# Attention: one PSUM bank for the context instead of two, units ordered by query half, and a fourth bank for the scores of the maxima

## The diff under test

The context has one bank instead of two. The list of units now has the four units of the first query half first, then the eight of the second; before, they alternated by key tile. `FIRST` and `LAST` follow. So the first weighing of a half waits for the copy of the half before it out of the same bank. The bank that is freed goes to the ring of the maxima's scores, which has four banks instead of three (and `masked_scores` four slots).

```diff
--- before.py
+++ after.py
@@ -890,8 +890,8 @@
 
 
 
-    SM, ST, CTX = 0, 3, 6
-    RING = 3
+    SM, ST, CTX = 0, 4, 7
+    SRING, RING = 4, 3
     RMAX = HPG * QT
 
     spans = []
@@ -903,12 +903,8 @@
         spans.append((n, hh, qt, k0, P * qt + P - k0))
     NS = len(spans)
     HALF = NS // 2
-    units = []
-    for kt in range(QT):
-        if P * kt < BANK:
-            units.append((kt, P * kt, BANK - P * kt))
-        q0 = max(BANK, P * kt)
-        units.append((kt, q0, T - q0))
+    units = [(kt, P * kt, BANK - P * kt) for kt in range(BANK // P)]
+    units += [(kt, max(BANK, P * kt), T - max(BANK, P * kt)) for kt in range(QT)]
     NU = len(units)
     PROBS = 4
 
@@ -935,7 +931,7 @@
     MT_AT = sum(sum(exps[:n]) / sum(exps) < after_maxima for n in range(len(exps)))
     order.insert(order.index(("scores", MT_AT, 0)), ("maxima_T", 1, MT_AT))
     ST_GROUP = NF + 1
-    FIRST = {0: 0, 1: 1}
+    FIRST = {0: 0, 1: BANK // P}
     LAST = {u[1] // BANK: n for n, u in enumerate(units)}
     LOADS = len(Q_PARTS) + len(K_PARTS)
     STORES = 2 * HPG
@@ -958,7 +954,7 @@
         probs = sb("probs", [P, PROBS, HPG, BANK])
         mask = sb("mask", [P, BANK])
         ident = sb("ident_bf", [P, P], BF16)
-        unused = sb("masked_scores", [P, RING, BANK], BF16)
+        unused = sb("masked_scores", [P, SRING, BANK], BF16)
         rowmax = sb("rowmax", [P, NS])
         mparts = sb("rowmax_parts", [P, MPART, RMAX], BF16)
         mT = sb("rowmax_T", [MPART * RMAX, P], BF16)
@@ -1002,7 +998,7 @@
                              mT[:]).then_inc(m_rows, 16)
 
             def store(g):
-                sp.wait_ge(ctx_free, 2 * g + 4)
+                sp.wait_ge(ctx_free, 1 + 2 * g + 2)
                 for hh in range(HPG):
                     sp.dma_start(context[g, DH * hh:DH * hh + DH, :], out[32 * hh:32 * hh + DH, :]).then_inc(ctx_stored, 16)
                 sp.wait_ge(dn_done, CREDIT + g)
@@ -1067,7 +1063,7 @@
                 if n == 0:
                     pe.wait_ge(qk_in[slot], 16 * LOADS * loaded(g))
                 pe.wait_ge(sm_free, NS * g + n + 1)
-                nc.tensor.matmul(psum[:, SM + n % RING, 0:keys], q[0:SROWS, slot, hh, P * qt:P * qt + P],
+                nc.tensor.matmul(psum[:, SM + n % SRING, 0:keys], q[0:SROWS, slot, hh, P * qt:P * qt + P],
                                  k[0:SROWS, slot, k0:k0 + keys], start=True, stop=True).then_inc(sm_ps, 1)
 
             def maxima_T(g):
@@ -1098,7 +1094,7 @@
                 else:
                     pe.wait_ge(st_free, RING + st_index(g, filled[u]) + 1)
                 for hh in range(HPG):
-                    last = nc.tensor.matmul(psum[32 * hh:32 * hh + 2 * DH, CTX + bank, q0 % BANK:q0 % BANK + w],
+                    last = nc.tensor.matmul(psum[32 * hh:32 * hh + 2 * DH, CTX, q0 % BANK:q0 % BANK + w],
                                             v[:, slot, kt, :], probs[:, u % PROBS, hh, 0:w],
                                             start=u == FIRST[bank], stop=u == LAST[bank])
                 last.then_inc(probs_free, 1)
@@ -1125,7 +1121,7 @@
         @block.scalar
         def _(act):
             act.sem_inc(st_free, RING)
-            act.sem_inc(ctx_free, 2)
+            act.sem_inc(ctx_free, 1)
 
             def copy_maxima(g):
                 act.wait_ge(mT_ps, g + 1)
@@ -1136,7 +1132,7 @@
                 act.wait_ge(probs_free, PROBS + NU * g + LAST[bank] + 1)
                 if bank == 0:
                     act.wait_ge(ctx_stored, 16 * STORES * g)
-                nc.scalar.copy(out[:, BANK * bank:BANK * bank + BANK], psum[:, CTX + bank, :]).then_inc(ctx_free, 1)
+                nc.scalar.copy(out[:, BANK * bank:BANK * bank + BANK], psum[:, CTX, :]).then_inc(ctx_free, 1)
 
             copy_maxima(0)
             for g in range(NKV):
@@ -1157,14 +1153,14 @@
         @block.vector
         def _(dve):
             nc.vector.memset(k[SROWS:P, :, :], -1.0).then_inc(const_ready, 1)
-            dve.sem_inc(sm_free, RING)
+            dve.sem_inc(sm_free, SRING)
             dve.sem_inc(dn_done, CREDIT)
             dve.sem_inc(probs_free, PROBS)
             dve.wait_ge(const_ready, 6)
 
             def row_max(g, n):
                 column, _, _, k0, keys = spans[n]
-                scores, to = psum[:, SM + n % RING, 0:keys], rowmax[:, column:column + 1]
+                scores, to = psum[:, SM + n % SRING, 0:keys], rowmax[:, column:column + 1]
                 if n == 0 and g:
                     dve.wait_ge(m_parts, g)
                 dve.wait_ge(sm_ps, NS * g + n + 1)
@@ -1172,14 +1168,14 @@
                     nc.vector.tensor_reduce(to, scores, mybir.AxisListType.X, ALU.max).then_inc(sm_free, 1)
                 else:
                     dve.sem_inc(apart, 1)
-                    nc.vector.tensor_tensor_reduce(out=unused[:, n % RING, 0:keys], in0=scores,
+                    nc.vector.tensor_tensor_reduce(out=unused[:, n % SRING, 0:keys], in0=scores,
                                                    in1=mask[:, BANK - keys:BANK], scale=1.0, scalar=NEG, op0=ALU.add,
                                                    op1=ALU.max, accum_out=to).then_inc(sm_free, 1)
 
             def cut(g):
 
                 last = rowmax[:, 0:RMAX].rearrange("p (h t) -> p h t", h=HPG)[:, :, QT // 2:QT]
-                dve.wait_ge(sm_free, RING + NS * g + NS)
+                dve.wait_ge(sm_free, SRING + NS * g + NS)
                 nc.vector.tensor_tensor(last, last, rowmax[:, RMAX:NS].rearrange("p (h t) -> p h t", h=HPG),
                                         ALU.max).then_inc(m_step, 1)
                 dve.wait_ge(m_step, 2 * g + 1)
```

## The program it belongs to

```python
def attn(x, Wq, Wk, Wv, Wo):                  # b=2, t=1024, H=32, HKV=8, DH=16, G=4
    q = (x @ Wq.T).reshape(b, t, H, DH).transpose(0, 2, 1, 3)
    k = (x @ Wk.T).reshape(b, t, HKV, DH).transpose(0, 2, 1, 3)
    v = (x @ Wv.T).reshape(b, t, HKV, DH).transpose(0, 2, 1, 3)
    q, k = rope(q), rope(k)
    qg = q.reshape(b, HKV, G, t, DH)
    scores = jnp.einsum('bhgtd,bhkd->bhgtk', qg, k) / math.sqrt(DH)
    scores = jnp.where(causal, scores, jnp.finfo(jnp.float32).min)
    attn = jax.nn.softmax(scores, axis=-1)
    ctx = jnp.einsum('bhgtk,bhkd->bhgtd', attn, v)
    return ctx.reshape(b, H, t, DH).transpose(0, 2, 1, 3).reshape(b, t, E) @ Wo.T

x = x + 0.5 * ffn(layernorm(x))
x = x + attn(layernorm(x))
x = x + 0.5 * ffn(layernorm(x))
```

## Where the time went without the edit

| | before |
|---|---|
| median of 3 runs | 1607.47 us (1604.32 to 1608.76) |
| the profiled execution | 1601.44 us, span 1599.4 us |
| TensorE, VectorE, ScalarE, GpSimd busy, share of the span | 88%, 48%, 33%, 18% |
| attention: first and last exponential start | 643.6 and 1102.5 us |
| stretch 780 to 840 us: TensorE, VectorE, ScalarE, GpSimd busy | 57.76, 50.57, 42.47, 10.19 us of 60 |
| granted TensorE clock in that stretch | 1.00 |

### One profiled run, no edit

One profiled execution on the slowest core, in us unless ns is written; L12 is line 12 of the kernel. 1 busy time (PEld: TensorE's weight loads), 2 busy tenths in 40 slices (PEclk: granted clock), 3 DMA queues, 4 the chain that ended last, 5 costly groups with the idle time before them and its releaser, 6 DMA issues. The chain is left out here.

```text
span 1599.4 us, 19571 instructions
## 1 busy us (share of the span) xinstructions
PE 1408.8 (88%) x7017; PEld 893.0 (56%) x7017; DVE 762.9 (48%) x1953; ACT 534.1 (33%) x1005; POOL 280.0 (18%) x305
## 2 busy tenths in 40 slices
PE   4999999999766547899999999996666999999999
PEld 3787878878555431222222222221554878878787
DVE  5433222221166668788888888860342223232212
ACT  4222121111122220667767767775111111111111
POOL 1111111111124460111111111111000111111111
PEclk9999999999977775899999999998777999999999
DMA  5210102010233352242332322402962002020100
GB/s 180 71 50 31 49 0 80 1 53 1 73 78 86 83 124 31 36 61 36 50 54 37 57 46 36 66 12 61 231 163 86 1 1 79 1 79 1 53 0 27
DMA packets 95376, 90.57 MB, mean 57 GB/s; under 512 B 50496, under 2 KB 58688, under 8 KB 95280
## 3 DMA queue, kind: packets, MB, share of 16 engines
q1 hardware_dynamic: 91840, 88.97, 23.1%
q10 hardware_dynamic: 3440, 0.36, 0.2%
HBM read 62.82 MB, written 25.95 MB: 56 GB/s over the span
## 5 line engine op out<-in xcount | busy, mean ns | idle before, releaser
L1149 ACT ACTIVATE probs<-psum 128x512 f32<-128x512 f32 (+1 forms) x608 | 313.9, 579 | 134.3 <-PE psum L1085 131.8
L1070 PE MATMUL psum<-k_stack,q_stack 96*128 96x512 bf16 (+3 forms) x768 | 253.6, 349 | 50.1 <-DMA k_stack<-k_parts 28.6
L1175 DVE CUSTOM_DVE_ANT_0 masked_scores<-psum,mask 128x128 bf16<-128x128 f32 (+3 forms) x512 | 234.5, 484 | 37.1 <-PE psum L1070 30.8
L637 DVE SCALAR_TENSOR_TENSOR ffn_hid<-ffn_hid,psum 128x512 f32<-128x512 f32 (+1 forms) x88 | 60.5, 688 | 360.9 <-ACT ffn_hid L587 360.9
L493 POOL TENSOR_TENSOR ffn_hidL<-ffn_hid,ffn_hidH 128x512 fp32r<-128x512 f32 (+1 forms) x88 | 114.1, 1297 | 645.1 <-ACT ffn_hidH L593 645.1
L1085 PE MATMUL psum<-q_stack,k_stack 98*128 98x512 bf16 (+1 forms) x608 | 221.6, 373 | 5.8 <-DMA q_stack<-rowmax_T 3.1
L1070 PEld LDWEIGHTS psum<-k_stack,q_stack 96*128 96x128 bf16 x768 | 74.8, 98 | 245.8 <-DVE rowmax L1175 126.4
L1172 DVE TENSOR_REDUCE rowmax<-psum 128x1 f32<-128x512 f32 x256 | 176.1, 688 | 41.6 <-PE psum L1070 41.5
L1101 PE MATMUL psum<-probs,v_ones 128*32 128x512 f32 (+3 forms) x1536 | 163.4, 498 | 0.3 <-POOL probs L1057 0.3
L587 ACT ACTIVATE ffn_hid<-psum 128x512 f32<-128x512 f32 (+1 forms) x88 | 52.7, 599 | 332.1 <-PE psum L551 332.1
L1057 POOL TENSOR_SCALAR_AFFINE_SELECT probs<-probs 128x512 f32<-128x512 f32 x128 | 81.5, 637 | 425.4 <-ACT probs L1149 425.4
(11 more groups left out here) (115 smaller groups left out, 1673.4 us busy)
## 6 DMA issues: line engine op xcount, KB each, us to landing
q_stack<-q_parts SPq DMA_DIRECT2D x96, 128.0 KB, 4.4
q_parts<-parts SPq DMA_DIRECT2D x48, 128.0 KB, 1.8
ffn_x<-L_attn_x SPq DMA_DIRECT2D x4, 1024.0 KB, 7.1
ffn_res<-L_attn_x SPq DMA_DIRECT2D x4, 1024.0 KB, 5.5
x<-ffn_res SPq DMA_DIRECT2D x16, 256.0 KB, 2.0
attn_x<-x SPq DMA_DIRECT2D x4, 1024.0 KB, 6.1
context<-ctx_out SPq DMA_DIRECT2D x64, 64.0 KB, 2.5
ctx_sb<-context SPq DMA_DIRECT2D x4, 1024.0 KB, 7.5
```

The lines of the kernel that those rows point to most:

```text
L637: nc.vector.scalar_tensor_tensor(out=slot, in0=slot, scalar=1.0, in1=psum[0:FH[c], GATE, :], op0=ALU.add, op1=ALU.mult).then_inc(gated_don ...
L1070: nc.tensor.matmul(psum[:, SM + n % RING, 0:keys], q[0:SROWS, slot, hh, P * qt:P * qt + P], k[0:SROWS, slot, k0:k0 + keys], start=True, st ...
L1149: nc.scalar.activation(probs[:, u % PROBS, hh:hh + heads, 0:units[u][2]], st_tile(g, a), ACT.Exp, scale=DH ** -0.5).then_inc(st_free, 1)
L1175: nc.vector.tensor_tensor_reduce(out=unused[:, n % RING, 0:keys], in0=scores, in1=mask[:, BANK - keys:BANK], scale=1.0, scalar=NEG, op0=AL ...
```

## Expected

The prediction saw no engine full in the steady attention: TensorE, busy almost throughout, had weight loads waiting on VectorE. Thirteen groups at +19 us and three at -4 gave +15 us, so 1622 us, range 1597 to 1642.

## Timing with the edit

Run time went up by 3.5%.

| | before | after |
|---|---|---|
| median | 1607.21 us (1604.32 to 1608.76) | 1663.01 us (1662.22 to 1664.43) |
| ratio to before, 95% interval | | 1.035 [1.0332, 1.0368] |
| the profiled execution | 1601.44 us, span 1599.4 us | 1662.36 us, span 1660.3 us |
| start of the first and of the last context copy, in the trace | 665.79, 1104.49 us | 655.47, 1163.44 us |
| thirteen periods of the groups with loads | 382.88 us, 29.45 each | 442.77 us, 34.06 each |

The change made the kernel slower by 55.8 us. A period here runs from one group's second-half context copy to the next group's. In the two profiled executions the thirteen periods differ by 59.9 us and the spans by 60.9 us, so the whole loss lies in these periods.

What follows compares the result with a forecast made beforehand.

Steps and rivals of the forecast that it cites:

- a gain from the fourth bank: Steady attention: relaxed waits of the maxima's weight loads on VectorE save about 4% of a period, from 29.3 to about 28.1 us.
- The stores land about 11.9 us after a group's last weighing: Context stores and denominators queue behind thirteen loads; the first-half copy, reached after 8.2 us, makes ScalarE wait some 3.5 us.
- The forecast's own times, 795.39 and 807: In the trace before: a group's last weighing at 795.39, and its denominators landing near 807, given as about 11.9 us.
- From there to the next group's last weighing: After the stores land: 0.6 us for the copy, then 0.65 of a group, 18.3 us at the faster pace.
- A period grows by 1.5 us, thirteen times: Groups with loads ahead of the stores take 30.8 us, 1.5 more than before; thirteen of them add 19 us.
- Three groups have no loads ahead of the stores: Groups without loads ahead of their stores gain 1.2 us each from the change, -4 us for the three.
- The strongest way to the other side: Remaining 0.65 of a group runs at VectorE's busy share, 16.1 us; group 28.6, time near 1595 us; faster given 0.20.

## Afterwards

### Why the prediction was wrong

The prediction said 1622 us with a range of 1597 to 1642: slower by 15 us, because the first half's copy must wait for the previous group's stores, less a gain from the fourth bank. The direction and the wait were right; the size was not.

**The main cause of the slowdown is that wait.** The copy of the first query half goes into the same output tile from which the previous group is being stored, and the new order reaches it when those stores have not landed. With one context bank, TensorE cannot go on without that copy. With two output tiles instead of one and all else as changed, the kernel took 1577.3 us instead of 1663.0, 1.8% faster than the kernel before on the same chip (1605.4). So one missing buffer costs some 85 us and hides a gain of 28.

What each part is worth follows from five times: 1605.4 us for the kernel before, 1601.3 for the changed kernel with two output tiles and only three banks for the maxima, 1577.3 for it with two tiles and four banks, 1633.2 for it with one tile and the gap filled with repeated matmuls, and 1663.0 as it is. (This last was timed on another chip, beside 1607.2 us for the kernel before, so the parts add up to 57.6 us and not to 55.8.)

| part | from | us |
|---|---|---|
| one context bank and the new order, no wait for stores, three banks for the maxima | 1605.4 to 1601.3 | -4 |
| the fourth bank for the maxima's scores | 1601.3 to 1577.3 | -24 |
| the wait for the stores, TensorE kept busy in it | 1577.3 to 1633.2 | +56 |
| the lower clock after the wait | 1633.2 to 1663.0 | +30 |

Point by point:

- *The stores land about 11.9 us after a group's last weighing, and the copy is reached after 8.2, so ScalarE waits some 3.5 us.* The mechanism was right and the sizes near. On average over thirteen groups the copy starts 12.3 us after the second-half copy, with waits of 3.7 to 5.7 us, 4.5 on average. (The forecast's own times, 795.39 and 807, lie 11.6 us apart and not 11.9.) It would have been reached after 7.7 us, as the run with two output tiles shows.
- *From there to the next group's last weighing: 0.6 for the copy and 18.3 for the rest, 18.9 together.* This term was mis-sized, and it is the step that failed: the changed kernel took 21.7 us (a whole group of 34.06 less the 12.32 until the copy). I had charged the time that TensorE stands still and then let it go on at full pace. But it goes on at half clock. Around one group's copy TensorE has no matmul for 4.15 us, and for about 4 us behind that the granted clock is 0.54 and 0.61; in three of the thirteen groups the lower clock lasted 8 to 9 us. With the gap filled with repeated matmuls, the clock stayed at 1.00 and this part took 19.4 us, though the wait was still there. So 2.3 of the 2.8 us that were missing are the clock. Thirteen times 2.8 is some 36 of the 41 us by which the forecast missed. The other 0.5 is not the pace, which without waits was faster than forecast (27.56 us a group for 28.1). The 18.3 stood for 0.65 of a group, and more than that was left behind the copy: 18.8 us at full clock, 0.68 of 27.56. Why it was more is not shown.
- *A period grows by 1.5 us, thirteen times.* It grew by 4.6 us, from 29.45 to 34.06: 12.3 + 21.7 instead of 11.9 + 18.9, and the base was 29.45 rather than 29.3.
- *Three groups have no loads ahead of the stores and gain 1.2 us each, 4 in all.* In the traces they gained 0.9: the first group's second-half copy came 2.1 us sooner, and the last two groups took 1.1 us longer. The last two took as long with two output tiles, 45.4 us with four banks and 45.5 with three, so there the fourth bank gave almost nothing.
- *The fourth bank shortens a period by about 1.2 us where nothing waits.* It was worth more, 1.57 us: 29.13 us with three banks and 27.56 with four, both with two output tiles.
- *The strongest way to the other side, a group of 28.6 us because the fourth bank lets the rest run at VectorE's busy share.* It did not come: the copy and the rest took 19.4 us even at full clock, against 16.7 by this way. Without any wait, VectorE is busy 24.54 us of a period of 27.54, but TensorE 27.16.

Could the forecast have had a price for the clock? The steady part of the profile before gave none: TensorE's waits there were at most 1.0 us and the clock was 1.00. A later stage of the same trace gave one (us from and to, length, busy time of PE, PEld, DVE, ACT and POOL, then the granted clock, the DMA share and GB/s):

```profile
1174.00:1179.00 5.00, 5.00 (x23) 3.81 (x21) 0.00 (x0) 0.00 (x0) 0.00 (x0) 1.00 1.07 154
1179.00:1185.00 6.00, 0.01 (x1) 0.00 (x0) 5.47 (x10) 2.42 (x4) 0.00 (x0) 0.93 0.58 214
1185.00:1190.00 5.00, 4.84 (x12) 3.80 (x13) 1.83 (x4) 0.00 (x0) 0.00 (x0) 0.50 0.26 96
```

In the output projection, TensorE waits 6.15 us for VectorE and then starts 12 matmuls in 5 us, at a clock of 0.50, against 23 in the 5 us before the wait.

The Trainium skill, "TensorE: Matmul & The Clock Gate", section "Part 1: The HAM clock gate", puts the rule so: "the default state is throttled, and activity releases the throttle." This case agrees: a clock of 0.50 to 0.59 in the 4 us behind each of eleven gaps, and 1.00 when the gaps were filled.

Why do the stores land so late? Not for their size: the last of them, the denominators, land 1.7 us after issue. They stand last in one queue. In the trace before, the thirteen loads and eight stores of a group took from 795.39 to 805.78 us to issue, half a microsecond each. Putting the stores first made the copy's wait vanish, but then TensorE stood still 3.5 to 5.0 us a group for the keys behind them, and the kernel took 1665.6 us. The Trainium skill, "DMA: Bandwidth & Descriptors", section "Issuing engines are not separate DMA queues", says that starting DMAs from several engines saves only the time on the sequencer that starts them, which is usually small beside the DMA itself. For a single DMA this case agrees: half a microsecond of issuing stands against 1.7 us to landing for the denominators and 4.4 for the loads of `q_stack` (medians). But 21 of them issued one after the other take 10.4 us, and the last lands only behind that. No run here issued any of them from another engine, so what that would save is not shown.

### What to carry to other kernels

When a reordering lets a buffer be written earlier, look up when its last reader is done, counted with all that is queued ahead of that reader; if the new place comes sooner, give the buffer a second copy rather than reorder the queue, which may only move the wait. When a change can make TensorE stand still for some microseconds in each round, count the slower clock that follows as well as the gap, and look for its price in any stage of the profile before where TensorE waits that long. A freed PSUM bank can be worth its price (24 us here) and still not show until the new wait is gone.

### What the runs showed of the hardware that was not expected

More work on TensorE made the kernel faster: 221 extra matmuls in thirteen gaps took the time from 1663.0 to 1633.2 us, because the granted clock stayed at 1.00 instead of falling to 0.50 to 0.59 in the 4 us behind the copy. The gaps that had this effect showed no matmul for 3.5 to 5.5 us. A shorter gap was not cheaper: behind three gaps of 3.5 to 3.8 us the lower clock lasted 8 to 9 us, behind the ten others 3 to 5 us. In the steady part of the kernel before, where TensorE's waits were at most 1.0 us, the clock did not fall.
